# Keeping the hidden activations of a quantized FFN in float32 and quantizing them in pieces of 512 columns

## The chip, the cores and the metric

The kernel runs on all 8 cores of one Trainium2 chip. Each core runs the same program on its own part of the data: the batch has four sequences of 4096 tokens, and two cores share a sequence. No core waits for another. The metric is the time of one execution in device microseconds (us), taken from the slowest core.

## What is computed

A hybrid layer: attention over the whole sequence, a quantized feed-forward network (FFN), windowed attention, and the same FFN again, each with a residual. The change touches the FFN alone. Cut to that:

```python
def act_quant(x):
    scale = 127.0 / clip(max(abs(x), axis=-1), EPS, None)
    return clip(round(x * scale), -128, 127), scale
def qlinear(x, w, b):                     # wq holds -1, 0 or 1
    xq, sx = act_quant(x); wq, sw = weight_quant(w)
    return xq @ wq.T / (sx * sw) + b
def ffn(x):                               # dim 1024, hidden 4096
    h = qlinear(layernorm(x), w1, b1)
    h = gelu(h)
    return qlinear(h, w2, b2)
x = x + ffn(layernorm(x))                 # twice, with other layers between
```

Every activation row is scaled by its own largest magnitude. So the second product can't start on a row before all 4096 hidden values of it are known.

## The kernel before

A core keeps 24 tiles of 128 tokens as float32 in SBUF (`x_buf`). The FFN is built by `emit_ffn`, which is called twice: for all 24 tiles (called FFN one below) and, near the end of the program, for the core's own 16 (FFN two). Both weights have been quantized before and lie in HBM as bf16. `emit_ffn` has two halves, with a barrier before each, at which every engine waits for every semaphore.

**The first half** holds the quantized `w1` in SBUF (`w1qr`) and runs over the tiles. VectorE and ScalarE compute the layer norm (L1202 to L1245), VectorE finds the largest magnitude of a row (L1246) and its reciprocals. ScalarE scales the tile into `zp` (L1261). VectorE rounds in six operations (L1271 to L1276), each of which the next waits for. TensorE transposes the result (L1288), and the row of scales (L1291). ScalarE copies both out of PSUM (L1301, L1302). TensorE multiplies in eight groups of 512 columns (L1319, L1323). ScalarE applies Gelu to each group and writes `hbf` (L1336). SyncE's queue stores `hbf` to `hq_sp` in HBM. The ScalarE instruction of the next tile's Square (L1209) stands behind the last Gelu in ScalarE's program. VectorE's row sum of the next tile (L1202) needs nothing of this tile's Gelu and runs early.

**The second half** holds the quantized `w2` (`w2qr`), and SyncE's queue loads the hidden tile from `hq_sp` into `hld`, two tiles in turn. For each tile the program of every engine is written in this order:

- VectorE finds the largest magnitude over 4096 columns (L1389) and forms the scales (L1391 to L1398).
- Four times, for a quarter of 1024 columns: ScalarE scales it into `zp` (L1410), then VectorE rounds it (L1418 to L1423) and writes it back over `hld`. There is one `zp`, so ScalarE's next quarter waits for VectorE's last operation.
- TensorE transposes the four quarters (L1438, with the scales at L1442 for the first), ScalarE copies them out (L1452, L1454). In ScalarE's program all four copies stand behind all four scalings.
- TensorE multiplies in two groups of 32 products (L1470, L1474). Before each group it waits on the tokens of all 33 loads of `w2` and `b2`, in every tile.
- VectorE adds the result into `x_buf` (L1484). The next tile's search for the largest magnitude stands behind this in VectorE's program.

A Python helper `vlink` gives an operation of VectorE a semaphore increment and makes the engine wait for it. `WTOK` is a wait for a DMA. `emit_wt_transpose`, the attention stages and the quantization of the weights are untouched.

Of the kernel before, what the change touches and what calls it, by code (L numbers as in the profile page):

```python
# [8 lines left out]
F32 = mybir.dt.float32  # L9
# [93 lines left out]
def build_program():  # L103
# [48 lines left out]
    hq_sp = dscr("hq_sp", [NT_PROC * 128, DHID])  # L152
# [5 lines left out]
    with contextlib.ExitStack() as TOP:  # L158
# [993 lines left out]

        def emit_ffn(tiles, tag):
            emit_barrier()
            with contextlib.ExitStack() as PF:
# [7 lines left out]
                ybf = EF(nc.sbuf_tensor("ybf_%s" % tag, [128, D], BF16))  # L1163
# [3 lines left out]
                hbf = EF(nc.sbuf_tensor("hbf_%s" % tag, [128, DHID], BF16))  # L1167
                zp = EF(nc.sbuf_tensor("zp_%s" % tag, [128, D], F32))
                ip_ = EF(nc.sbuf_tensor("ip_%s" % tag, [128, D], I32))
                wp_ = EF(nc.sbuf_tensor("wp_%s" % tag, [128, D], F32))  # L1170
# [16 lines left out]
                ck_x5, ck_st5, ck_sq5, ck_ch5, ck_s25, ck_R5 = {}, {}, {}, {}, {}, {}  # L1187
                ck_ap5, ck_am5, ck_sx5, ck_qx5, ck_tx5, ck_ex5, ck_zx5 = {}, {}, {}, {}, {}, {}, {}
                ck_m15, ck_g5, ck_ah5, ck_sh5, ck_qh5, ck_th5, ck_eh5, ck_sp5 = {}, {}, {}, {}, {}, {}, {}, {}

                for ti, t_ in enumerate(tiles):
# [45 lines left out]
                    def _(v, ti=ti, st=st, xa=xa, bb=bb):  # L1237
                        v.wait_ge(SEM["ac"], ck_s25[ti])
                        if ti >= 1:
                            v.wait_ge(SEM["ac"], ck_zx5[ti - 1])  # L1240
# [4 lines left out]
                        vlink(v, v.tensor_tensor(ybf[:], yf[:], betr[:], ALU.add))  # L1245
                        vlink(v, v.reduce_max(st[:, 14:15], ybf[:],  # L1246
# [9 lines left out]
                    @block.scalar  # L1256
                    def _(s, ti=ti, st=st, bb=bb):
                        s.wait_ge(SEM["ve"], ck_sx5[ti])
                        if ti >= 1:
                            s.wait_ge(SEM["ve"], ck_qx5[ti - 1])  # L1260
                        ins = s.activation(zp[:], ybf[:], AF.Copy,  # L1261
                                           scale=st[:, 15:16], bias=128.5)
                        INC(ins, "ac")
                        ck_zx5[ti] = mark("ac")

                    @block.vector
                    def _(v, ti=ti, bb=bb):
                        v.wait_ge(SEM["ac"], ck_zx5[ti])
                        if ti >= 1:
                            v.wait_ge(SEM["pe"], ck_tx5[ti - 1])  # L1270
                        vlink(v, v.tensor_copy(ip_[:, 0:D], zp[:]))  # L1271
                        vlink(v, v.tensor_copy(wp_[:], ip_[:, 0:D]))
                        vlink(v, v.tensor_tensor(zp[:], zp[:], wp_[:], ALU.subtract))
                        vlink(v, v.scalar_tensor_tensor(wp_[:], zp[:], 1.0, wp_[:], ALU.is_ge, ALU.add))
                        vlink(v, v.scalar_tensor_tensor(wp_[:], zp[:], 0.0, wp_[:], ALU.is_ge, ALU.add))
                        ins = v.tensor_scalar(xqb[:], wp_[:], 129.0, None,  # L1276
                                              ALU.subtract)
                        INC(ins, "ve")
                        ck_qx5[ti] = mark("ve")

                    @block.tensor
                    def _(t, ti=ti, bb=bb):
                        t.wait_ge(SEM["ve"], ck_qx5[ti])
# [24 lines left out]
                    for sl in range(8):  # L1308
# [23 lines left out]
                        def _(s, ti=ti, sl=sl, bb=bb, bank=bank):  # L1332
# [6 lines left out]
                            ck_g5[ti].append(mark("ac"))  # L1339

# [8 lines left out]
            with contextlib.ExitStack() as PF2:  # L1349
# [3 lines left out]
                hld = EF(nc.sbuf_tensor("hld_%s" % tag, [128, 2 * DHID], BF16))  # L1353
                hqi = EF(nc.sbuf_tensor("hqi2_%s" % tag, [128, DHID], BF16))
                zp = EF(nc.sbuf_tensor("zp2_%s" % tag, [128, D], F32))
                ip_ = EF(nc.sbuf_tensor("ip2_%s" % tag, [128, D], I32))
                wp_ = EF(nc.sbuf_tensor("wp2_%s" % tag, [128, D], F32))
# [15 lines left out]
                ck_ah2, ck_zq2, ck_vq2, ck_tq2b, ck_eq2 = {}, {}, {}, {}, {}  # L1373
                for ti, t_ in enumerate(tiles):
                    bb = ti % 2

                    @block.sync
                    def _(sync, ti=ti, t_=t_, bb=bb):
                        if ti >= 2:
                            sync.wait_ge(SEM["pe"], ck_tq2b[(ti - 2, 3)])  # L1380
                        ck_hx[ti] = DMA(sync, "sy", hld[:, bb * DHID:(bb + 1) * DHID],
                                        hq_sp.rearrange("(n p) c -> p n c", p=128)[:, t_, :])

                    @block.vector
                    def _(v, ti=ti, bb=bb):
                        WTOK(v, ck_hx[ti])
# [15 lines left out]
                    for qtr in range(4):  # L1402
                        @block.scalar
                        def _(s, ti=ti, bb=bb, qtr=qtr):
                            s.wait_ge(SEM["ve"], ck_ah2[ti])
                            if qtr > 0:
                                s.wait_ge(SEM["ve"], ck_vq2[(ti, qtr - 1)])
                            elif ti >= 1:
                                s.wait_ge(SEM["ve"], ck_vq2[(ti - 1, 3)])
                            ins = s.activation(zp[:], hld[:, bb * DHID + qtr * D: bb * DHID + (qtr + 1) * D],  # L1410
                                               AF.Copy, scale=st2[:, bb * 4 + 1:bb * 4 + 2], bias=128.5)
                            INC(ins, "ac")
                            ck_zq2[(ti, qtr)] = mark("ac")

                        @block.vector
                        def _(v, ti=ti, bb=bb, qtr=qtr):
                            v.wait_ge(SEM["ac"], ck_zq2[(ti, qtr)])
                            vlink(v, v.tensor_copy(ip_[:], zp[:]))  # L1418
                            vlink(v, v.tensor_copy(wp_[:], ip_[:]))
                            vlink(v, v.tensor_tensor(zp[:], zp[:], wp_[:], ALU.subtract))  # L1420
                            vlink(v, v.scalar_tensor_tensor(wp_[:], zp[:], 1.0, wp_[:], ALU.is_ge, ALU.add))  # L1421
                            vlink(v, v.scalar_tensor_tensor(wp_[:], zp[:], 0.0, wp_[:], ALU.is_ge, ALU.add))
                            ins = v.tensor_scalar(hld[:, bb * DHID + qtr * D: bb * DHID + (qtr + 1) * D],  # L1423
                                                  wp_[:], 129.0, None, ALU.subtract)
                            INC(ins, "ve")
                            ck_vq2[(ti, qtr)] = mark("ve")

                    for g in range(4):
                        @block.tensor
                        def _(t, ti=ti, bb=bb, g=g):  # L1430
                            t.wait_ge(SEM["ve"], ck_vq2[(ti, g)])
# [5 lines left out]
                            for j in range(8):  # L1437
                                ins = t.transpose(bank[:, j * 128:(j + 1) * 128],  # L1438
                                                  hld[:, bb * DHID + g * D + j * 128: bb * DHID + g * D + (j + 1) * 128],
# [8 lines left out]
                        def _(s, ti=ti, g=g):  # L1448
# [9 lines left out]

                    ck_m25[ti] = []
# [757 lines left out]
```

## Time and profile before

| | |
|---|---|
| median of 3 runs | 19508.94 us (19501.98 to 19516.47) |
| the profiled execution's own time | 19517.83 us |
| span of its slowest core, core 2 | 19516.3 us |
| first half of FFN one, from its first Square to the barrier | 11032.6 to about 12176 us |
| second half of FFN one | 12215.2 to about 13831 us |
| the two halves of FFN two | 17610 to about 18376 us, 18413.8 to about 19492 us |
| busy over the span | TensorE 32%, VectorE 19%, ScalarE 46% |

The span is the time from the first to the last instruction of the core in the trace; the execution's own time is 1.5 us more. The eight cores end within 28 us of each other.

### The profile page before, as it was taken

To read this page: it belongs to the slowest core of one execution; us is meant where nothing else is said; L and a number is where in the kernel's file an instruction comes from. 1 tells how busy PE (TensorE), PEld (TensorE's weight loads), DVE (VectorE), ACT (ScalarE), POOL (GpSimd) and SP (SyncE) were. 2 spreads that over 40 slices of the span, in tenths; PEclk is the share of its full clock that TensorE was granted. 3 is DMA by queue.
4 is the path that set the end of the run, shared out by engine and by line. 5 is a ranking of instruction groups with operands and counts; after the bars stand their busy time and mean duration, and the time that the engine had idled before them with its cause. 6 is when DMAs were issued, how large, how long until landed. Compare 5 with 4: busy or idle time off the path is not lost.

```text
span 19516.3 us, 89012 instructions; the slowest of 8 cores (19488.6 to 19516.3 us)
## 1 busy us (share of the span) xinstructions
PE 6197.0 (32%) x20646; PEld 1947.9 (10%) x20902; DVE 3677.1 (19%) x4979; ACT 8898.3 (46%) x9905; POOL 66.1 (0%) x112
## 2 busy tenths in 40 slices
PE   2332333333333333333320244233333222233333
PEld 1111000000000000000000011111111000001111
DVE  1112100000000000000033322444211211112244
ACT  4444455555555555555512354222465344444422
POOL 0000000000000000000000000000000000000000
PEclk7665555555555555555555566666665555556666
DMA  2211000000000000000031100000111000001100
GB/s 42 27 30 33 23 0 6 0 6 0 6 0 6 0 6 0 6 0 0 10 111 47 60 23 31 27 15 15 25 20 22 10 9 9 13 5 38 41 15 28
DMA packets 314815, 376.30 MB, mean 19 GB/s; under 512 B 250561, under 2 KB 255842, under 8 KB 297826
## 3 DMA queue, kind: packets, MB, share of 16 engines
q1 hardware_dynamic: 301106, 345.35, 6.3%
q0 software_dynamic: 13232, 25.23, 0.7%
q8 instruction: 221, 3.62, 0.1%
q14 instruction: 256, 2.10, 0.0%
HBM read 279.60 MB, written 109.81 MB: 20 GB/s over the span
## 4 chain that ended last, share of the span: by engine, by line
ACT 37%; PE 29%; DVE 17%; issue 9%; DMA 6%; ACTq 1%; DVEq 1%; SPq 0%; another core or an unknown queue 0%; POOL 0%; POOLq 0%
ACT L824 10%; ACT PT L824 5%; PE ps L842 5%; ACT PT L826 5%; PE ps L810 4%; PE ps L1319 3%; PE ps L844 3%; PE ps L1470 3%; ACT L1942 3%; PE ps L478 2%; DMA wld<-w 2%; ACT PT L1942 1%; DMA xt<-x_full 1%; PE ps L1990 1%; DVE wp_f L1421 1%
## 5 line engine op out<-in xcount | busy, mean ns | idle before, releaser
L824 ACT ACT_TABLE_LOAD x1536 | 1970.7, 1283 | 2922.3 <-PE ps L811 2922.3
L842 PE MATMUL ps<-PT,vhp 128*65 128x512 bf16 x1536 | 931.4, 606 | 4470.0 <-ACT PT L826 4470.0
L860 DVE RECIPROCAL recs<-ps 1x512 f32<-1x512 f32 x48 | 160.9, 3352 | 6856.7 <-PE ps L844 6856.7
L1410 ACT ACT_TABLE_LOAD x160 | 205.3, 1283 | 1935.7 <-DVE st_f L1398 1160.2
L824 ACT ACTIVATE PT<-ps,bmat 128x512 bf16<-128x512 f32 x1536 | 1055.5, 687 | 18.4
L826 ACT ACTIVATE PT<-ps,bmat 128x512 bf16<-128x512 f32 x1536 | 1045.3, 681 | 0.0
L810 PE MATMUL ps<-qhp,khp 64*128 64x512 bf16 x1536 | 925.7, 603 | 142.6 <-ACT rbc L885 127.4
L844 PE MATMUL ps<-PT,vhp 128*65 128x512 bf16 x1536 | 969.6, 631 | 0.0
L811 PE MATMUL ps<-qhp,khp 64*128 64x512 bf16 x1536 | 931.6, 607 | 0.0
L1942 ACT ACT_TABLE_LOAD x384 | 492.7, 1283 | 692.1 <-PE ps L1921 676.9
L1470 PE MATMUL ps<-w2qr_f,hqi_f 128*128 128x512 bf16 x2482 | 646.2, 419 | 259.6 <-issue 238.4
L842 PEld LDWEIGHTS ps<-PT,vhp 128*65 128x65 bf16 x1536 | 201.4, 131 | 5203.5 <-issue 5203.5
L1319 PE MATMUL ps<-w1qr_f,xqf_f 128*128 128x512 bf16 x2496 | 675.7, 415 | 120.3 <-ACT strow_f L1302 116.8
L1438 PE MATMUL ps<-ident_bf,hld_f 128*128 128x128 bf16 x1280 | 161.9, 307 | 1674.4 <-DVE hld_f L1423 1163.7
L1990 PE MATMUL ps<-PT,vbuf 128*65 128x512 bf16 x384 | 232.9, 607 | 1133.0 <-DVE PT L1957 571.6
L1336 ACT ACT_TABLE_LOAD x320 | 410.6, 1283 | 235.0 <-PE ps L1323 234.8
L1957 DVE TENSOR_TENSOR PT<-PT,wmk 128x512 bf16<-128x512 bf16 x448 | 190.6, 425 | 1613.6 <-ACT PT L1942 1183.1
L478 PE MATMUL ps<-qkvWp,xf 128*128 128x512 bf16 x1360 | 423.0, 466 | 174.2 <-ACT xf L462 172.1
L452 PE MATMUL ps<-ident_bf,xln 128*128 128x128 bf16 x448 | 56.6, 306 | 1052.7 <-DVE xln L437 1052.7
L1288 PE MATMUL ps<-ident_bf,xqb_f 128*128 128x128 bf16 x320 | 40.5, 306 | 1042.0 <-DVE xqb_f L1276 1042.0
L1120 PE MATMUL ps<-ident_bf,wqt 128*128 128x128 bf16 x512 | 63.5, 307 | 925.0 <-DVE wqt L1103 899.2
L1470 PEld LDWEIGHTS ps<-w2qr_f,hqi_f 128*128 128x128 bf16 x2560 | 265.5, 106 | 621.0 <-issue 389.4
(335 smaller groups left out, 10889.5 us busy)
## 6 DMA issues: line engine op xcount, KB each, us to landing
hq_sp<-hbf_f SPq DMA_DIRECT2D x40, 1024.0 KB, 3.8
hld_f<-hq_sp SPq DMA_DIRECT2D x40, 1024.0 KB, 4.9
wld<-w SPq DMA_DIRECT2D x64, 512.0 KB, 3.9
wld<-w SPq DMA_DIRECT2D x16, 2048.0 KB, 8.9
xt<-x_full SPq DMA_DIRECT2D x32, 512.0 KB, 7.5
w1qr_f<-w1q_sp SPq DMA_DIRECT2D x16, 1024.0 KB, 18.5
w2qr_f<-w2q_sp SPq DMA_DIRECT2D x64, 256.0 KB, 5.1
xt<-x_proc SPq DMA_DIRECT2D x24, 512.0 KB, 4.3
```

Source lines behind the costliest of these rows:

```text
L478: t.matmul(bank[:, 0:512], xf2[:, b * D + c * 128: b * D + (c + 1) * 128], qkvWp[:, c * 3072 + sl * 512:(c * 3072) + (sl + 1) * 512], star ...
L810: t.matmul(PS[bp * 2][:, 0:512], kB[0:64, :], qA, start=True, stop=True)
L811: ins = t.matmul(PS[bp * 2 + 1][:, 0:512], kB[64:128, :], qB, start=True, stop=True, tile_position=(64, 0))
L824: s.activation(PT[:, slA * 512:(slA + 1) * 512], PS[bp * 2][:, 0:512], AF.Exp, bias=bmat[:, 2 * hp:2 * hp + 1], scale=0.125)
L826: ins = s.activation(PT[:, slB * 512:(slB + 1) * 512], PS[bp * 2 + 1][:, 0:512], AF.Exp, bias=bmat[:, 2 * hp + 1:2 * hp + 2], scale=0.125)
L842: t.matmul(PS[pvb][0:65, 0:512], vA, PT[:, slA * 512:(slA + 1) * 512], start=(kb == 0), stop=(kb == NKB - 1))
L844: ins = t.matmul(PS[pvb + 1][0:65, 0:512], vB, PT[:, slB * 512:(slB + 1) * 512], start=(kb == 0), stop=(kb == NKB - 1))
L1319: t.matmul(bank[:, 0:512], xqf[:, c * 128:(c + 1) * 128], w1qr[:, c * DHID + sl * 512: c * DHID + (sl + 1) * 512], start=(c == 0), stop=False)
L1336: ins = s.activation(hbf[:, sl * 512:(sl + 1) * 512], bank[:, 0:512], AF.Gelu, scale=st[:, 5:6])
L1470: t.matmul(bank[:, 0:512], hqi[:, c * 128:(c + 1) * 128], w2qr[:, c * D + half * 512: c * D + (half + 1) * 512], start=(c == 0), stop=False)
L1942: ins = s.activation(PT7[:, slA * 512:(slA + 1) * 512], PS[bp * 2][:, 0:512], AF.Exp, bias=bmat_b[:, 8 + u:9 + u], scale=scale7)
L1990: ins = t.matmul(PS[pvb][0:65, 0:512], vv, PT7[:, slA * 512:(slA + 1) * 512], start=(ki == 0), stop=(ki == nk - 1))
```

## The change

`hbf`, `hq_sp` and `hld` become float32. In the first half the bf16 copy `ybf` goes, and the float32 `yf` is used in its place. A new table `shtab_g` takes the largest magnitude of each hidden row: VectorE now finds it in the first half from `hbf`, after the last Gelu of a tile, and the second half only copies it. The six rounding operations and the scaling before them work on 512 columns, in both halves, so `zp`, `ip_` and `wp_` are half as wide. In the second half `hld` holds two quarters (1024 columns each) and not two tiles, loads come by the quarter, and the rounded quarter goes to a new bf16 tile `hqq`, one quarter wide. The transposition of a quarter and its copy out of PSUM are written directly behind its rounding, in all engines' programs. The waits for the constants and the weights are taken once, on VectorE before the first tile, and leave the later tiles' VectorE code and all of TensorE's.

```diff
-    hq_sp = dscr("hq_sp", [NT_PROC * 128, DHID])
+    hq_sp = dscr("hq_sp", [NT_PROC * 128, DHID], F32)
...
+        shtab_g = E(nc.sbuf_tensor("shtab_g", [128, 32], F32))
...
-                hbf = EF(nc.sbuf_tensor("hbf_%s" % tag, [128, DHID], BF16))
-                zp = EF(nc.sbuf_tensor("zp_%s" % tag, [128, D], F32))
+                hbf = EF(nc.sbuf_tensor("hbf_%s" % tag, [128, DHID], F32))
+                zp = EF(nc.sbuf_tensor("zp_%s" % tag, [128, 512], F32))
...
-                        for tk in tok_c:
-                            WTOK(v, tk)
+                        if ti == 0:
+                            for tk in tok_c:
+                                WTOK(v, tk)
...
-                        vlink(v, v.tensor_tensor(ybf[:], yf[:], betr[:], ALU.add))
-                        vlink(v, v.reduce_max(st[:, 14:15], ybf[:],
+                        vlink(v, v.tensor_tensor(yf[:], yf[:], betr[:], ALU.add))
+                        vlink(v, v.reduce_max(st[:, 14:15], yf[:],
...
+                    for sub in range(2):
+                        @block.scalar
+                        def _(s, ti=ti, st=st, sub=sub):
+                            s.wait_ge(SEM["ve"], ck_sx5[ti])
+                            if sub == 1:
+                                s.wait_ge(SEM["ve"], ck_qx5[(ti, 0)])
+                            elif ti >= 1:
+                                s.wait_ge(SEM["ve"], ck_qx5[(ti - 1, 1)])
+                            ins = s.activation(zp[:], yf[:, sub * 512:(sub + 1) * 512],
+                                               AF.Copy, scale=st[:, 15:16], bias=128.5)
...
+                        @block.vector
+                        def _(v, ti=ti, sub=sub):
+                            v.wait_ge(SEM["ac"], ck_zx5[(ti, sub)])
+                            if sub == 0 and ti >= 1:
+                                v.wait_ge(SEM["pe"], ck_tx5[ti - 1])
...
+                            ins = v.tensor_scalar(xqb[:, sub * 512:(sub + 1) * 512], wp_[:],
+                                                  129.0, None, ALU.subtract)
...
+                                s.wait_ge(SEM["ve"], ck_hm5[ti - 1])
...
+                    @block.vector
+                    def _(v, ti=ti):
+                        v.wait_ge(SEM["ac"], ck_g5[ti][7])
+                        ins = v.reduce_max(shtab_g[:, ti:ti + 1], hbf[:],
+                                           AX.X, apply_absolute_value=True)
...
-                hld = EF(nc.sbuf_tensor("hld_%s" % tag, [128, 2 * DHID], BF16))
+                hld = EF(nc.sbuf_tensor("hld_%s" % tag, [128, 2 * D], F32))
+                hqq = EF(nc.sbuf_tensor("hqq_%s" % tag, [128, D], BF16))
...
+                def emit_qload(ti, t_, qtr):
+                    @block.sync
+                    def _(sync, ti=ti, t_=t_, qtr=qtr):
+                        prev = ck_zq2.get((ti, qtr - 2, 1)) if qtr >= 2 else (
+                            ck_zq2.get((ti - 1, qtr + 2, 1)) if ti >= 1 else None)
+                        if prev:
+                            sync.wait_ge(SEM["ac"], prev)
+                        ck_hx[(ti, qtr)] = DMA(
...
-                        vlink(v, v.reduce_max(st2[:, bb * 4:bb * 4 + 1], hld[:, bb * DHID:(bb + 1) * DHID],
-                                              AX.X, apply_absolute_value=True))
+                        vlink(v, v.tensor_copy(st2[:, bb * 4:bb * 4 + 1], shtab_g[:, ti:ti + 1]))
...
+                        for sub in range(2):
+                            @block.scalar
+                            def _(s, ti=ti, bb=bb, qtr=qtr, sub=sub):
+                                s.wait_ge(SEM["ve"], ck_ah2[ti])
+                                WTOK(s, ck_hx[(ti, qtr)])
...
+                            @block.vector
+                            def _(v, ti=ti, bb=bb, qtr=qtr, sub=sub):
...
-                    for g in range(4):
                         @block.tensor
-                        def _(t, ti=ti, bb=bb, g=g):
-                            t.wait_ge(SEM["ve"], ck_vq2[(ti, g)])
+                        def _(t, ti=ti, bb=bb, g=qtr):
+                            t.wait_ge(SEM["ve"], ck_vq2[(ti, g, 1)])
...
-                            for tk in tok_c2:
-                                WTOK(t, tk)
```

## Rows read from the trace of the kernel before

**Rows 1.** The profile's chain that ended last, share of the span by engine:

```profile
ACT 37%; PE 29%; DVE 17%; issue 9%; DMA 6%; ACTq 1%; DVEq 1%; SPq 0%; another core or an unknown queue 0%; POOL 0%; POOLq 0%
```

**Rows 2.** Windows: second half of FFN one; length, busy PE, PEld, DVE, ACT, POOL; PEclk, DMA:

```profile
12215.20:13831.00 1615.80, 503.36 (x2329) 239.88 (x2376) 709.60 (x768) 457.33 (x408) 0.00 (x0) 0.62 0.04 15
```

**Rows 3.** Timeline, second half, FFN one, first and last tile: start, length, engine:

```profile
12215.20 4.42 DVE L1389 TENSOR_REDUCE st_f<-hld_f 128x1 f32<-128x4096 bf16 x1 [65.36 <-DMA hld_f<-hq_sp]
...
13762.90 4.41 DVE L1389 TENSOR_REDUCE st_f<-hld_f 128x1 f32<-128x4096 bf16 x1
```

**Rows 4.** Timeline, second half, one tile's start and first quarter:

```profile
12349.76 4.41 DVE L1389 TENSOR_REDUCE st_f<-hld_f 128x1 f32<-128x4096 bf16 x1
...
12355.62 1.28 ACT L1410 ACT_TABLE_LOAD   x1 [28.44 <-DVE st_f L1398]
...
12358.17 0.69 DVE L1418 CAST ip_f<-zp_f 128x1024 int32<-128x1024 f32 x1 [2.68 <-ACT zp_f L1410]
...
12364.54 1.28 ACT L1410 ACT_TABLE_LOAD   x1 [6.47 <-DVE hld_f L1423]
```

**Rows 5.** Timeline, the same tile's last quarter, products and successor:

```profile
12390.47 0.69 DVE L1423 TENSOR_SCALAR hld_f<-wp_f 128x1024 bf16<-128x1024 f32 x1
...
12393.81 1.01 ACT L1452 COPY hqi_f<-ps 128x1024 bf16<-128x1024 bf16 x1
...
12398.62 1.86 PE L1470 MATMUL ps<-w2qr_f,hqi_f 128*128 128x512 bf16 x4 [6.19 <-issue]
...
12416.06 4.41 DVE L1389 TENSOR_REDUCE st_f<-hld_f 128x1 f32<-128x4096 bf16 x1
```

**Rows 6.** Timeline, second half, the last tile, behind which nothing is loaded:

```profile
13811.83 3.57 PE L1470 MATMUL ps<-w2qr_f,hqi_f 128*128 128x512 bf16 x8 [6.27 <-issue]
```

**Rows 7.** Timeline, first half, one tile from the last Gelu to its products:

```profile
11219.40 0.69 ACT L1336 ACTIVATE hbf_f<-ps,stat_f 128x512 bf16<-128x512 f32 x1
11220.10 1.28 ACT L1209 ACT_TABLE_LOAD   x1
...
11233.08 1.28 ACT L1261 ACT_TABLE_LOAD   x1 [6.69 <-DVE stat_f L1252]
...
11235.69 0.69 DVE L1271 CAST ip_f<-zp_f 128x1024 int32<-128x1024 f32 x1 [2.75 <-ACT zp_f L1261]
...
11241.27 0.69 DVE L1276 TENSOR_SCALAR xqb_f<-wp_f 128x1024 bf16<-128x1024 f32 x1
...
11245.79 0.25 ACT L1302 CAST strow_f<-ps 1x128 bf16<-1x128 f32 x1
...
11246.29 3.57 PE L1319 MATMUL ps<-w1qr_f,xqf_f 128*128 128x512 bf16 x8 [2.85 <-ACT strow_f L1302]
```

**Rows 8.** Groups by line and shape, whole span: busy us, mean ns, idle before:

```profile
L1410 ACT ACT_TABLE_LOAD x160 | 205.3, 1283 | 1935.7 <-DVE st_f L1398 1160.2 <-DVE hld_f L1423 775.5
L1083 ACT ACTIVATE zq<-wld,sacc 128x1024 f32<-128x1024 f32 x32 | 36.8, 1149 | 0.4
L1083 ACT ACTIVATE zq<-wld,sacc 128x4096 f32<-128x4096 f32 x8 | 29.7, 3709 | 0.1
L1095 DVE CAST iq<-zq 128x4096 int32<-128x4096 f32 x8 | 18.4, 2295 | 217.3 <-ACT zq L1083 217.3
L1097 DVE TENSOR_TENSOR zq<-zq,wq 128x1024 f32<-128x1024 f32 x32 | 39.2, 1225 | 3.3
L1097 DVE TENSOR_TENSOR zq<-zq,wq 128x4096 f32<-128x4096 f32 x8 | 35.4, 4425 | 0.8
L1009 DVE TENSOR_REDUCE sacc<-wld 128x1 f32<-128x4096 f32 x8 | 35.4, 4420 | 19.7 <-DMA wld<-w 19.7
L1202 DVE TENSOR_REDUCE stat_f<-x_buf 128x1 f32<-128x1024 f32 x40 | 48.8, 1220 | 89.2 <-DMA w1qr_f<-w1q_sp 79.2 <-DVE xqb_f L1276 9.8
```

**Rows 9.** DMA issues, KB each, median us from issue to landing:

```profile
hld_f<-hq_sp SPq DMA_DIRECT2D x40, 1024.0 KB, 4.9
...
wld<-w SPq DMA_DIRECT2D x16, 2048.0 KB, 8.9
```

More of the change, by code:

```diff
@@ L1254, in _ @@
                         ck_sx5[ti] = mark("ve")
[L1256 to L1279, printed above, removed]
+                    for sub in range(2):
[8 more added lines that the diff above has]
+                                               AF.Copy, scale=st[:, 15:16], bias=128.5)
+                            INC(ins, "ac")
+                            ck_zx5[(ti, sub)] = mark("ac")
+                        @block.vector
[3 more added lines that the diff above has]
+                                v.wait_ge(SEM["pe"], ck_tx5[ti - 1])
+                            vlink(v, v.tensor_copy(ip_[:], zp[:]))
+                            vlink(v, v.tensor_copy(wp_[:], ip_[:]))
+                            vlink(v, v.tensor_tensor(zp[:], zp[:], wp_[:], ALU.subtract))
+                            vlink(v, v.scalar_tensor_tensor(wp_[:], zp[:], 1.0, wp_[:], ALU.is_ge, ALU.add))
+                            vlink(v, v.scalar_tensor_tensor(wp_[:], zp[:], 0.0, wp_[:], ALU.is_ge, ALU.add))
+                            ins = v.tensor_scalar(xqb[:, sub * 512:(sub + 1) * 512], wp_[:],
+                                                  129.0, None, ALU.subtract)
+                            INC(ins, "ve")
+                            ck_qx5[(ti, sub)] = mark("ve")
@@ L1281, in _ @@
                     @block.tensor
-                    def _(t, ti=ti, bb=bb):
-                        t.wait_ge(SEM["ve"], ck_qx5[ti])
+                    def _(t, ti=ti, st=st, bb=bb):
+                        t.wait_ge(SEM["ve"], ck_qx5[(ti, 1)])
                         if ti >= 2:
@@ L1373, in emit_ffn @@
                 ck_ah2, ck_zq2, ck_vq2, ck_tq2b, ck_eq2 = {}, {}, {}, {}, {}
+                def emit_qload(ti, t_, qtr):
[6 more added lines that the diff above has]
+                        ck_hx[(ti, qtr)] = DMA(
+                            sync, "sy", hld[:, (qtr % 2) * D:(qtr % 2 + 1) * D],
+                            hq_sp.rearrange("(n p) c -> p n c", p=128)[
+                                :, t_, qtr * D:(qtr + 1) * D])
                 for ti, t_ in enumerate(tiles):
                     bb = ti % 2
[L1377 to L1382, printed above, removed]
+                    emit_qload(ti, t_, 0)
+                    emit_qload(ti, t_, 1)
                     @block.vector
                     def _(v, ti=ti, bb=bb):
-                        WTOK(v, ck_hx[ti])
                         if ti >= 2:
                             v.wait_ge(SEM["ve"], ck_r25[ti - 2])
-                        vlink(v, v.reduce_max(st2[:, bb * 4:bb * 4 + 1], hld[:, bb * DHID:(bb + 1) * DHID],
-                                              AX.X, apply_absolute_value=True))
+                        if ti == 0:
+                            for tk in tok_c2:
+                                WTOK(v, tk)
+                        vlink(v, v.tensor_copy(st2[:, bb * 4:bb * 4 + 1], shtab_g[:, ti:ti + 1]))
                         vlink(v, v.tensor_scalar(st2[:, bb * 4:bb * 4 + 1], st2[:, bb * 4:bb * 4 + 1],
@@ L1402, in emit_ffn @@
                     for qtr in range(4):
[L1403 to L1426, printed above, removed]
@@ L1428, in emit_ffn @@
-                    for g in range(4):
+                        for sub in range(2):
[3 more added lines that the diff above has]
+                                WTOK(s, ck_hx[(ti, qtr)])
+                                prev = ck_vq2.get((ti, qtr, sub - 1)) if sub > 0 else (
+                                    ck_vq2.get((ti, qtr - 1, 1)) if qtr > 0 else (
+                                        ck_vq2.get((ti - 1, 3, 1)) if ti >= 1 else None))
+                                if prev:
+                                    s.wait_ge(SEM["ve"], prev)
+                                ins = s.activation(
+                                    zp[:],
+                                    hld[:, (qtr % 2) * D + sub * 512: (qtr % 2) * D + (sub + 1) * 512],
+                                    AF.Copy, scale=st2[:, bb * 4 + 1:bb * 4 + 2], bias=128.5)
+                                INC(ins, "ac")
+                                ck_zq2[(ti, qtr, sub)] = mark("ac")
+                            @block.vector
+                            def _(v, ti=ti, bb=bb, qtr=qtr, sub=sub):
+                                v.wait_ge(SEM["ac"], ck_zq2[(ti, qtr, sub)])
+                                if sub == 0:
+                                    prev = ck_tq2b.get((ti, qtr - 1)) if qtr > 0 else (
+                                        ck_tq2b.get((ti - 1, 3)) if ti >= 1 else None)
+                                    if prev:
+                                        v.wait_ge(SEM["pe"], prev)
+                                vlink(v, v.tensor_copy(ip_[:], zp[:]))
+                                vlink(v, v.tensor_copy(wp_[:], ip_[:]))
+                                vlink(v, v.tensor_tensor(zp[:], zp[:], wp_[:], ALU.subtract))
+                                vlink(v, v.scalar_tensor_tensor(wp_[:], zp[:], 1.0, wp_[:], ALU.is_ge, ALU.add))
+                                vlink(v, v.scalar_tensor_tensor(wp_[:], zp[:], 0.0, wp_[:], ALU.is_ge, ALU.add))
+                                ins = v.tensor_scalar(hqq[:, sub * 512:(sub + 1) * 512],
+                                                      wp_[:], 129.0, None, ALU.subtract)
+                                INC(ins, "ve")
+                                ck_vq2[(ti, qtr, sub)] = mark("ve")
@@ L1447, in _ @@
                         @block.scalar
-                        def _(s, ti=ti, g=g):
+                        def _(s, ti=ti, g=qtr):
                             s.wait_ge(SEM["pe"], ck_tq2b[(ti, g)])
@@ L1457, in _ @@
                             ck_eq2[(ti, g)] = mark("ac")
+                        if qtr + 2 < 4:
+                            emit_qload(ti, t_, qtr + 2)
                     ck_m25[ti] = []
```

25 lines of the change are left out of this document (13 added, 12 removed).

## Prediction

> **What bounds the kernel now.** I read the page's chain first, then the rows grouped by line, then the timeline of one tile in each half of the FFN. The chain is spread over ScalarE, TensorE and VectorE [rows 1], so no engine is full; what counts is the order in which they wait for each other. In the second half of FFN one ScalarE is busy 457 us of 1616, VectorE 710 and TensorE's matmuls 503 [rows 2]. These add up to 1670, about the stretch itself: the engines take turns.
>
> The timeline shows why. One tile runs from the search for the largest magnitude (L1389) at 12349.76 to the next tile's at 12416.06, 66.30 us [rows 4, 5]. Inside it nothing of another tile is done, because the residual addition waits for the products and the next search stands behind it on VectorE. So I can walk the tile like a single thread. Search 4.41; five small operations to the first scaling, 1.45, or 0.29 each with its link [rows 4]; four quarters of 8.92 (12355.62 to 12364.54) [rows 4]; from the end of the last rounding (12391.16) over the transposition to the end of its copy (12394.82), 3.66; 3.80 us in which TensorE does nothing; then the products and the addition, 21.24 us to the next search (12394.82 to 12416.06) less those 3.80 [rows 5]. The first to the last tile's search gives a mean period of (13762.90 - 12215.20) / 23 = 67.29 [rows 3], so the tile shown is a short one by 1.0.
>
> The first half is a chain too: the Square of the next tile (its table load at 11220.10) starts as the last Gelu ends (11220.09) [rows 7]. Only VectorE's row sum (1.22) [rows 8] is done early, in the shade of the products. There are 24 + 16 = 40 tiles, each through both halves; the attention stages aren't touched. All of the effect is therefore 40 times what a tile's chain gains or loses.
>
> **The change, part by part.** The sizes of 512 columns come from pairs of rows at 1024 and 4096 [rows 8]. ScalarE's scaling: (3709 - 1149) / 3072 = 0.833 ns a column, so 512 columns take 1149 - 427 = 722 ns. VectorE's two-input operations: (4425 - 1225) / 3072 = 1.042, so 692 ns. Its casts and one-input operations: 694 at 1024 columns [rows 4] and 2295 at 4096 [rows 8], 0.521 a column, so 427 ns. Half the columns is far from half the time.
>
> *Halves of a quarter.* Before: 2.55 from the table load's start to the first cast, and 6.37 from there to the next table load, of which 3 x 0.694 + 3 x 1.225 = 5.76 are operations and 0.61 links [rows 4]. After, for each half: 2.55 - 0.43 = 2.12, and 3 x 0.427 + 3 x 0.692 + 0.61 = 3.97, together 6.09. Each quarter also gets a second, already satisfied wait on VectorE; the first half of the FFN has one there now, and its load to cast takes 2.61 and not 2.55 [rows 7]. A quarter is then 12.24, which is 3.32 more. Second half: 4 x 3.32 = **+13.28** a tile. First half: 8.88 now (11233.08 to 11241.96) [rows 7]; then 2.18 + 3.97 + 2.12 + 3.88 = 12.15, **+3.27** a tile. Nothing hides this: there is one `zp`, and each scaling waits for the rounding before it.
>
> A table load of 1283 ns is in each of these halves. There are 160 loads for 160 scalings now, three in four of them behind another Copy scaling [rows 8, 4], so I count 200 new ones. The Trainium skill, page "ScalarE: Activation LUTs", section "Table sets: the hidden batching unit", says that a load is paid when the set changes, and that copy is in every set. By that rule none of the 200 would be there, and the sum below would be 258 us smaller. The trace doesn't agree: Copy follows Copy and the load is there each time.
>
> *Transposition beside its quarter.* Before, the first three quarters' transpositions lay in the shade of VectorE, and their copies either there or in front of the fourth's; only the last one's 3.66 shows. After, ScalarE's copy of quarter q stands ahead of its scaling of quarter q+1, and waits for the transposition, which waits for the rounding. So each of three quarters adds 3.66 in place of a hop of 0.09 and 0.02 more: 3 x 3.59 = **+10.77**. The first one carries the scales as well: the same step with them takes 4.08 (11241.96 to 11246.04) in the first half [rows 7], **+0.42**.
>
> *The search moves.* In the second half 4.41 with its link becomes one small operation of 0.29: **-4.22**. In the first half it stands behind the last Gelu and ahead of the row sum of the next tile, and Square waits for that sum. So both lie bare: 4.42 [rows 8] + 1.22 [rows 8] + some 0.27 for hops between engines (0.1 each, as in rows 4), **+5.91** in 38 tiles. float32 instead of bf16 costs the search nothing, 4.42 against 4.41 [rows 8, 4].
>
> *The waits.* TensorE starts its products 3.80 us after the copy, in the first half 0.25 after it [rows 5, 7]. The difference, 3.55, I give to the 33 waits for the weights' loads, all long satisfied. A load for a later tile starts at this point too, but it isn't the cause: in the last tile, behind which nothing is loaded, TensorE's idle time is the same (6.27 against 6.19) [rows 6, 5]. Without the waits: **-3.55**. If the cause were another, it would be 0. VectorE's 11 waits per tile in the first half go too; there they lay in the shade.
>
> *float32.* ScalarE's and VectorE's rates above are those of float32 already, and TensorE still reads bf16. A stored tile is 2 MB: such a transfer lands in 8.9 us, 1 MB in 4.9 [rows 9]. The next Gelu, 30 us later, waits for it in neither case. At the two barriers it adds about 4 us each; the first tile of a second half starts some 2.5 sooner, since its load is smaller and the small operations fit under it. Together +3.
>
> **The sum.** Second half 13.28 + 10.77 + 0.42 - 4.22 - 3.55 = 16.70, x 40 = 668. First half 3.27 x 40 + 5.91 x 38 = 131 + 225 = 356. Ends +3. In all +1027 us on the profiled execution's own 19517.8, which is 9 above the median of the runs; on the median it is 19508.9 + 1027 = **20536 us**, 5.3% slower.
>
> **Bounds.** TensorE's clock: after its idle time the products start 0.45 us apart (8 in 3.57) and later go twice as fast, at 2.4 and not 1.2 GHz; over the second half the granted clock is 0.62 [rows 2, 5, 6]. How many are slow differs by tile, which is the 1.0 between this tile and the mean. The new period shifts this by at most about that, either way, in both halves: -80 to +80. Steps between rows at 512: 0.1 us a half, 400 halves, -40 to +40. The waits: 0 to +142. Moving the row sum may cost less where it overlaps with the search's end: -20.
>
> **Rivals.**
> 1. *The 3.80 us before the products aren't the waits* but something that stays. For it: the profile calls it issue and not a wait. Against it: the first half, without such waits, lacks it. 20536 + 142 = 20678.
> 2. *No table load at a scaling that follows another Copy.* Each of the 200 new ones would save its 1.29: 258 less, 20278. Against it: 160 loads for 160 scalings [rows 8]. This is the rule of the Trainium skill's page named above.
> 3. *Late loads.* A quarter's load is issued when the scaling two quarters earlier is done, so it has a rounding, a transposition and a whole quarter, 3.97 + 3.66 + 12.24 + 3.66 = 23.5 us, and 0.5 MB lands within the 4.9 of 1 MB [rows 9]. Only if eight cores with twice the bytes took over 23.5 would it show; each us beyond costs 160. At 25: some 20780.
> 4. *Faster.* One mechanism: the second half-scaling and the transpositions slide under VectorE's work. Then a second-half tile has eight roundings of 3.97 behind one load to cast, 31.8 + 2.1 against 35.7; with -4.22 and -3.55 it is 9.6 shorter, -384. The first half has +225 and 2.18 + 3.97 + 3.88 = 10.03 against 8.88, +46. With the ends, -110: 19399. It decides as soon as halving and interleaving cost under 0.4 us a quarter (311 saved less 228, over 200 quarters), where I count 3.3 and more. Against it: the one `zp` and ScalarE's order of program forbid it.
>
> **Chances.** The forecast 0.86, rival 1 0.06, rival 2 0.03, rival 3 0.03, rival 4 0.02. About 0.2%, 39 us, is what a measurement of this kernel can tell from no change. Slower 0.97, same 0.01, faster 0.02. The forecast's own range is 20536 with its bounds at either side, 20420 to 20640; rival 1 widens it to 20680, and rivals 2 to 4 stay out.
>
> **What would show it.** In the changed profile: a second-half tile of about 84 us where it is 67.3; table loads at the second-half scaling 320 and at the first-half one 80; ScalarE at the copy out of PSUM directly followed by the next load; TensorE starting its products about 0.25 us after the last copy; Square's table load 5.9 us behind the last Gelu, with VectorE's 4.42 and 1.22 in the gap. The prediction is wrong if the loads don't double, if scalings wait for DMA, or if the gap before the products stays.

## The result, and the profile after

The changed kernel takes 20541.46 us (median of 8 runs, 20531.11 to 20608.75). The kernel before took 19513.90 beside it. The ratio is 1.053, with a 95% interval of 1.0519 to 1.0542: 5.3% slower, 20536 forecast. The profiled execution took 20551.59 us, its slowest core 20550.1.

The page's chain that ended last, by engine, is as spread as before [rows 1]:

```profile
ACT 38%; PE 29%; DVE 17%; issue 9%; DMA 5%; ACTq 1%; DVEq 1%; SPq 0%; POOL 0%; POOLq 0%
```

The first and last tile of the second half of FFN one, in the timeline, answer to [rows 3]. The search is gone from there, so the small copy marks the tile's start:

```profile
12430.02 0.15 DVE L1413 COPY st_f<-shtab_g 128x1 f32<-128x1 f32 x1 [32.72 <-DMA hld_f<-hq_sp]
...
14364.38 0.14 DVE L1413 COPY st_f<-shtab_g 128x1 f32<-128x1 f32 x1
```

(14364.38 - 12430.02) / 23 = 84.10 us a tile; it was 67.29. The window over that half, with columns as in [rows 2]:

```profile
12430.00:14450.00 2020.00, 509.47 (x2376) 239.85 (x2376) 699.20 (x1344) 608.67 (x600) 0.00 (x0) 0.59 0.08 25
```

VectorE is busy 699 us where it was 710. It does no more work than before: the search has left, and the halves' fixed costs nearly fill its place. ScalarE's 457 became 609, almost all of it table loads and the second scaling's fixed cost. TensorE has the same work. The stretch grew by 404 us, of which 151 are more work on ScalarE and the rest is work that lay side by side before and now lies end to end.

One tile's first two quarters in the timeline, to be set beside [rows 4]:

```profile
13021.15 1.28 ACT L1436 ACT_TABLE_LOAD   x1 [20.96 <-DVE st_f L1421]
13022.45 0.72 ACT L1436 ACTIVATE zp_f<-hld_f,st_f 128x512 f32<-128x512 f32 x1
13023.34 0.43 DVE L1451 CAST ip_f<-zp_f 128x512 int32<-128x512 f32 x1 [2.37 <-ACT zp_f L1436]
...
13027.31 1.28 ACT L1436 ACT_TABLE_LOAD   x1 [4.14 <-DVE hqq_f L1456]
...
13033.57 1.01 PE L1470 MATMUL ps<-ident_bf,hqq_f 128*128 128x128 bf16 x8 [15.51 <-DVE hqq_f L1456]
...
13036.22 1.01 ACT L1484 COPY hqi_f<-ps 128x1024 bf16<-128x1024 bf16 x1
...
13037.40 1.28 ACT L1436 ACT_TABLE_LOAD   x1
...
13052.18 1.01 ACT L1484 COPY hqi_f<-ps 128x1024 bf16<-128x1024 bf16 x1
13053.21 1.28 ACT L1436 ACT_TABLE_LOAD   x1
```

The first half-scaling to the second: 6.16 us (6.09 forecast, and 0.06 for the wait that stands in the first of them). The first quarter, with the scales: 16.25. The second: 53.21 - 37.40 = 15.81, forecast 12.24 + 3.59 = 15.83. The load at 13053.21 starts 0.02 us behind its copy: in ScalarE's program it stands right behind it.

The last copy and the products of that tile, beside [rows 5]; TensorE's idle time before its first product was 6.19 and is 2.64:

```profile
13084.16 1.01 ACT L1484 COPY hqi_f<-ps 128x1024 bf16<-128x1024 bf16 x1
13085.42 8.46 PE L1503 MATMUL ps<-w2qr_f,hqi_f 128*128 128x512 bf16 x32 [2.64 <-ACT hqi_f L1484]
```

And one tile of the first half, beside [rows 7], from the last Gelu to the end of rounding:

```profile
11827.29 0.69 ACT L1342 ACTIVATE hbf_f<-ps,stat_f 128x512 f32<-128x512 f32 x1
11828.08 4.42 DVE L1350 TENSOR_REDUCE shtab_g<-hbf_f 128x1 f32<-128x4096 f32 x1 [26.57 <-ACT hbf_f L1342]
...
11832.42 1.21 DVE L1204 TENSOR_REDUCE stat_f<-x_buf 128x1 f32<-128x1024 f32 x1
11833.70 1.28 ACT L1211 ACT_TABLE_LOAD   x1 [5.72 <-DVE stat_f L1204]
...
11846.66 1.28 ACT L1266 ACT_TABLE_LOAD   x1 [6.68 <-DVE stat_f L1254]
...
11858.37 0.43 DVE L1281 TENSOR_SCALAR xqb_f<-wp_f 128x512 bf16<-128x512 f32 x1
```

Square's table load starts 5.72 us behind the Gelu's end; it was 0.01. Scaling and rounding take 11858.80 - 11846.66 = 12.14 (8.88 before, 12.15 forecast). The groups by line show the table loads and the operations at 512 columns. Their times had been interpolated, 722 ns for the scaling and 427 and 692 for VectorE's:

```profile
L1436 ACT ACT_TABLE_LOAD x320 | 410.6, 1283 | 1513.8 <-DVE st_f L1421 809.3 <-DVE hqq_f L1456 663.3 <-DMA hld_f<-hq_sp 39.0
L1436 ACT ACTIVATE zp_f<-hld_f,st_f 128x512 f32<-128x512 f32 x320 | 230.8, 721 | 3.8
L1454 DVE SCALAR_TENSOR_TENSOR wp_f<-zp_f,wp_f 128x512 f32<-128x512 f32 x320 | 221.6, 692 | 34.9 <-DVE zp_f L1453 1.8
...
L1456 DVE TENSOR_SCALAR hqq_f<-wp_f 128x512 bf16<-128x512 f32 x320 | 136.6, 427 | 35.7 <-DVE wp_f L1455 2.3
...
L1266 ACT ACT_TABLE_LOAD x80 | 102.6, 1283 | 433.6 <-DVE stat_f L1254 267.9 <-DVE xqb_f L1281 165.6
```

The two profiled executions differ by 1034 us. Of this the two FFN calls, each from its first row sum to its last addition, have 1008; the other 26 lie in stages that the change doesn't touch. The slowest core of the changed kernel reached FFN one at 11038.8 us and that of the kernel before at 11030.0. The eight cores of one execution differ by more than that: 10980 to 11039 in the changed kernel, 10996 to 11030 in the one before.

### The profile page after: what moved, and what is told of

Read it like the earlier page. It is cut to its first block, busy times and chain, and to the rows that moved or that the text cites. A ratio compares the mean times of both kernels' runs of the same rounds, so it can differ in the third digit from the quotient of the medians.

```text
span 20550.1 us, 90392 instructions; the slowest of 8 cores (20476.9 to 20550.1 us)
## 1 busy us (share of the span) xinstructions
PE 6264.0 (30%) x20902; PEld 1950.2 (9%) x20902; DVE 3870.8 (19%) x6219; ACT 9212.4 (45%) x10305; POOL 66.1 (0%) x112
## 4 chain that ended last, share of the span: by engine, by line
ACT 38%; PE 29%; DVE 17%; issue 9%; DMA 5%; ACTq 1%; DVEq 1%; SPq 0%; POOL 0%; POOLq 0%
ACT L824 10%; ACT PT L824 5%; PE ps L842 5%; ACT PT L826 4%; PE ps L810 4%; PE ps L1324 3%; PE ps L844 3%; PE ps L1503 3%; ACT L1975 2%; PE ps L478 2%; ACT L1436 2%; DMA wld<-w 1%; ACT PT L1975 1%; DMA xt<-x_full 1%; ACT zp_f L1436 1%
## 5 line engine op out<-in xcount | busy, mean ns | idle before, releaser
L824 ACT ACT_TABLE_LOAD x1536 | 1970.7, 1283 | 2922.4 <-PE ps L811 2922.4
L1436 ACT ACT_TABLE_LOAD x320 | 410.6, 1283 | 1513.8 <-DVE st_f L1421 809.3
L1470 PE MATMUL ps<-ident_bf,hqq_f 128*128 128x128 bf16 x1280 | 161.9, 307 | 2486.4 <-DVE hqq_f L1456 2380.5
L1975 ACT ACT_TABLE_LOAD x384 | 492.7, 1283 | 694.8 <-PE ps L1954 694.8
L1484 ACT ACT_TABLE_LOAD x160 | 205.3, 1283 | 866.8 <-PE ps L1470 641.8
L1342 ACT ACT_TABLE_LOAD x320 | 410.6, 1283 | 229.0 <-PE ps L1328 227.9
L1350 DVE TENSOR_REDUCE shtab_g<-hbf_f 128x1 f32<-128x4096 f32 x40 | 176.8, 4420 | 1030.2 <-ACT hbf_f L1342 1030.2
```

The source lines that it names most:

```text
L824: s.activation(PT[:, slA * 512:(slA + 1) * 512], PS[bp * 2][:, 0:512], AF.Exp, bias=bmat[:, 2 * hp:2 * hp + 1], scale=0.125)
L1342: ins = s.activation(hbf[:, sl * 512:(sl + 1) * 512], bank[:, 0:512], AF.Gelu, scale=st[:, 5:6])
L1436: ins = s.activation(zp[:], hld[:, (qtr % 2) * D + sub * 512: (qtr % 2) * D + (sub + 1) * 512], AF.Copy, scale=st2[:, bb * 4 + 1:bb * 4 + ...
L1975: ins = s.activation(PT7[:, slA * 512:(slA + 1) * 512], PS[bp * 2][:, 0:512], AF.Exp, bias=bmat_b[:, 8 + u:9 + u], scale=scale7)
```

## The experiments

Each kernel was timed beside the kernel before on its own chip, and ratios are to that. 1.0% is 195 us.

**The waits, put back (`a_waits`) and taken out alone (`b_once`).**

```diff
                             t.wait_ge(SEM["ac"], ck_eq2[(ti, 3)])
+                            for tk in tok_c2:
+                                WTOK(t, tk)
```

> The changed kernel with one thing put back: TensorE again waits on the 33 loads of w2 and b2 before each group of products, in every tile. My theory: these satisfied waits are the 3.55 us between the last copy and the products, so 40 tiles cost 40 x 3.55 = +142 us: 20541 + 142 = 20683 us, and TensorE's idle time before a tile's first product goes from 2.64 to about 6.2 us. Rival: the gap came from something else in the kernel before (the load issued at that point, or a slow start of the products); then the time stays at 20541 and the idle time at 2.64.

1.0592 (1.0576 to 1.0608), 20665.21 us. TensorE's idle time before a tile's first product, by groups, is 250.3 / 40 = 6.26 us:

```profile
L1505 PE MATMUL ps<-w2qr_f,hqi_f 128*128 128x512 bf16 x2560 | 654.1, 420 | 250.3 <-issue 250.3
```

The mean from one tile's addition to the next goes from 84.14 to 87.70, 3.56 more. `b_once` is the same cut in the kernel before, where only the first tile's first group waits:

```diff
-                            for tk in tok_c2:
-                                WTOK(t, tk)
+                            if ti == 0 and half == 0:
+                                for tk in tok_c2:
+                                    WTOK(t, tk)
```

> The kernel before with only TensorE's waits for w2 and b2 taken once instead of before each group of every tile. The waits put back in the changed kernel cost 124 us, so this should win 124 to 142: 19509 - 133 = 19376 us. Rival, there they cost time only because the products started sooner; here nothing: 19509.

0.994 (0.9926 to 0.9953), 19371.29 us, 120 less than the kernel before beside it; the mean from addition to addition is 63.68 where it was 67.34, 3.66 less. The gap was the waits. 3.6 us for 33 of them is 0.11 us each. Over both FFN calls the traces have 142 us more in `a_waits` and 144 less in `b_once`, the 40 x 3.6 expected; the median times say 124 and 120, and their intervals reach 174 and 144.

**The order (`a_order`).** The transpositions of all four quarters go behind all half-scalings, with `hqq` four quarters wide:

```diff
-                hqq = EF(nc.sbuf_tensor("hqq_%s" % tag, [128, D], BF16))
+                hqq = EF(nc.sbuf_tensor("hqq_%s" % tag, [128, DHID], BF16))
...
                         if qtr + 2 < 4:
                             emit_qload(ti, t_, qtr + 2)
+
+                    for qtr in range(4):
                         @block.tensor
```

> The changed kernel, but the transpositions and copies of a tile's four quarters again stand behind all eight half-scalings, with a rounded tile four quarters wide. My theory: three quarters give back 3.59 us and the first one's scales 0.42, 11.2 a tile; but the four copies now trail the last scaling by 2.58 + 3 x 2.31 = 9.5 us where rounding and the last transposition and copy took 3.97 + 3.66 = 7.6, so 1.9 of it goes again: 9.3 x 40 = -372, 20169 us. Rival, the copies are hidden in full: -448, 20093. Rival, the transpositions lay beside other work in the changed kernel too: 20541.

1.0336 (1.0321 to 1.0351), 20165.04 us, 376 less than the change where 372 were expected. The mean from addition to addition is 75.08, 9.06 less than with the change's order. The copies show what kept it from 11.2, since their table loads have next to no idle time before them (2.9 us in all, where it was 866.8): they run one behind the other and trail the last scaling.

```profile
L1485 ACT ACT_TABLE_LOAD x160 | 205.3, 1283 | 2.9
```

**Whole quarters in the second half (`a_full`).**

```diff
-                zp = EF(nc.sbuf_tensor("zp2_%s" % tag, [128, 512], F32))
+                zp = EF(nc.sbuf_tensor("zp2_%s" % tag, [128, D], F32))
...
-                        for sub in range(2):
+                        for sub in (1,):
```

> The changed kernel, but its second half scales and rounds whole quarters of 1024 columns (the first half of the FFN still works on 512). My theory: 3.32 us a quarter come back, 13.28 x 40 = -531: 20010 us, with 160 table loads at the scaling and a quarter's period of 12.5 us in place of 15.8. Rival, the halves overlap enough that the count of columns sets the time: under -100, 20441 or more.

1.027 (1.0253 to 1.0287), 20036.47 us: 505 less than the change where 531 were expected. A quarter in the timeline is 12740.00 - 12727.43 = 12.57 us:

```profile
12727.43 1.28 ACT L1436 ACT_TABLE_LOAD   x1
...
12740.00 1.28 ACT L1436 ACT_TABLE_LOAD   x1
```

**float32 (`a_bf16`, `a_bf16_2`, `a_again`).** `hbf`, `hq_sp` and `hld` are bf16 again, all else as changed.

```diff
-    hq_sp = dscr("hq_sp", [NT_PROC * 128, DHID], F32)
+    hq_sp = dscr("hq_sp", [NT_PROC * 128, DHID])
```

> The changed kernel with the hidden values in bf16 again (hbf, hq_sp, hld), so stores and loads carry half the bytes; all else as changed. My theory: float32 costs nothing inside the tiles and about 4 us at each of the two barriers: 20541 - 8 = 20533 us. Rival, twice the bytes on all cores slow the loads or the other engines: more than 40 us come back, 20500 or less.

1.0512 (1.0497 to 1.0526) on one chip, against 1.053 on another: this said too little, so the pair ran together.

> The changed kernel as it is, once more, so that the bf16 version next to it is compared on one chip. 1.053 times the kernel before, as measured.

> The changed kernel with bf16 hidden values again, beside the changed kernel on the same chip. Its first run was 1.0512 times the kernel before on another chip, which left 0 to 60 us open. Theory: 8 us at the barriers, so within 20 us of the changed kernel. Rival, float32 costs by its bytes: 40 us or more under it.

1.0518 (1.0502 to 1.0533) with float32, 1.0521 (1.0505 to 1.0536) with bf16; 20517.83 and 20519.88 us. The total times show no cost of float32; the 8 us that I had put at the barriers are below what they resolve. The traces do show something of that size. Inside FFN one's second half a tile takes 84.14 us with float32 and 84.13 with bf16, but the two FFN calls together take 5689 us in `a_again` and 5683 in `a_bf16_2` (mean of the eight cores). It lies at the barriers: from the last Gelu of a first half to the first scaling of the second it is 39.1 and 39.4 us with float32, 36.8 and 35.3 with bf16.

**The search alone (`b_search`).** The kernel before, with the search behind the last Gelu and a copy in its old place.

```diff
+                    @block.vector
+                    def _(v, ti=ti):
+                        v.wait_ge(SEM["ac"], ck_g5[ti][7])
+                        ins = v.reduce_max(shtab_g[:, ti:ti + 1], hbf[:],
+                                           AX.X, apply_absolute_value=True)
```

> The kernel before with one part of the change: the search for the largest magnitude over 4096 hidden values (still bf16) moves from the second half to the end of each tile of the first, and a small copy takes its place. My theory: the second half wins 4.22 x 40 = 169 us, the first loses 5.91 x 38 = 225, because the row sum of the next tile then lies bare too: +56 us, 19509 + 56 = 19565. Rival, a moved operation costs what it saves, 4.4 against 4.4: +0 to +10, 19515.

1.0025 (1.0015 to 1.0034), 19536.55 us: 45 more than the kernel before. In the first half the mean from Square to Square goes from 47.68 to 53.40 (+5.72); in the second the mean tile goes from 67.34 to 63.18 (-4.16). 5.72 x 38 - 4.16 x 40 = +51. A search that changes place is paid in its new place with its own length plus the row sum that it pushes out of the shade, and gives back only its own length in the old one.

**One body per engine (`a_merge`, `b_merge`).** The same instructions and waits in the same order. A small recorder collects what each engine's bodies emit and replays it in one body at the end of each half:

```diff
         def emit_ffn(tiles, tag):
             emit_barrier()
+            block = _Merged()
...
+                block.flush()
```

> The changed kernel with the same instructions and waits in the same order, but each engine's code of one half of the FFN is emitted as one body and not as many small ones with branches between. If a table load is placed once per body at the first activation and else only when the set changes, the second half loses 12 loads of 1.29 us a tile (8 at scalings, 4 at copies out of PSUM), 619 us in all, and the first half about 5 on its chain (Square, two scalings, the copy, the last Gelu), 258: 20541 - 877 = 19664 us. Rival, a load stands before an activation after every wait, whatever the body: 20541, with the count of loads as before.

1.0066 (1.0051 to 1.0081), 19639.32 us: 902 less than the change, 877 expected. All FFN loads together are now 82; the changed kernel has 1000 of them (320 Gelu, 320 and 80 at scalings, 160 and 40 copies, 40 Square, 40 square roots). That is one load for each of ScalarE's bodies, 13 a tile in the first half and 12 in the second:

```profile
L1188 ACT ACT_TABLE_LOAD x82 | 105.2, 1283 | 473.8 <-DVE stat_f L1188 223.2 <-PE ps L1188 176.0 <-DVE st_f L1188 37.7
```

In the timeline of a second-half tile (all replayed lines carry one line number), a scaling follows a copy directly, and then the rounding:

```profile
12506.02 1.01 ACT L1188 COPY hqi_f<-ps 128x1024 bf16<-128x1024 bf16 x1 [5.34 <-PE ps L1188]
12506.93 0.73 ACT L1188 ACTIVATE zp_f<-hld_f,st_f 128x512 f32<-128x512 f32 x1
12507.83 0.43 DVE L1188 CAST ip_f<-zp_f 128x512 int32<-128x512 f32 x1 [3.17 <-ACT zp_f L1188]
```

The mean tile there is 68.26 us, 15.9 less for 12 loads, 1.32 each. The merged kernel has no branches between its bodies either, on any engine, so the 1.32 include whatever branches cost; 12 loads of 1.283 are 15.4 of the 15.9. In the first half two loads a tile are left, where the function changes to Gelu and to the square root:

```profile
11516.12 1.28 ACT L1188 ACT_TABLE_LOAD   x1 [4.55 <-PE ps L1188]
...
11517.41 0.69 ACT L1188 ACTIVATE hbf_f<-ps,stat_f 128x512 f32<-128x512 f32 x1
...
11541.83 1.28 ACT L1188 ACT_TABLE_LOAD   x1 [2.25 <-DVE stat_f L1188]
11543.12 0.30 ACT L1188 ACTIVATE stat_f<-stat_f 128x1 f32<-128x1 f32 x2
```

> The kernel before with each engine's code of an FFN half emitted as one body. The loads on its chain go: in the second half four at the scalings and the last copy's, in the first Square, the scaling, the copy and the last Gelu, 5 + 4 = 9 a tile of 1.29 us, 464 in all: 1.0 - 464 / 19500 = 0.976 of the kernel before, about 19040 us. Rival, loads that came with the transposition interleaved in the changed kernel were the only bare ones: under 100 us.

0.9771 (0.9757 to 0.9786), 19066.47 us, 440 less than the kernel before beside it, 464 expected. So loads lay on the chain before the change too; the change put more of them there.

**A version beyond both (`b_over`, `b_best`).** From the kernel before: the waits once, and the addition of a tile written behind the rounding of the next.

```diff
+                    if ti >= 1:
+                        emit_resid(ti - 1, tiles[ti - 1])
+
                     for g in range(4):
                         @block.tensor
```

> The kernel before with the waits taken once and the residual addition of a tile behind the rounding of the next, in its many small bodies. VectorE's chain: 5.97 + 4 x 8.92 + 1.45 = 43.1 us a tile against 67.3, 40 tiles, 40 given back at the ends: -928, about 18570 us. Rival, the copies on ScalarE, with a table load each, trail the last scaling by 9.5 us and then hold the next tile's first scaling: 45 and more a tile, 18650.

0.9524 (0.9508 to 0.954), 18580.94 us. The mean from search to search is 42.9 us (43.1 expected). With one body per engine as well:

> A version from what the runs point to: the kernel before, with the waits taken once, each engine's code of an FFN half emitted as one body, and in the second half VectorE's residual addition of a tile written behind the rounding of the next tile, so that products and rounding lie side by side. Theory, VectorE's chain sets the period: search and small operations 5.97, four quarters without their table loads 4 x 7.63, addition 1.45, together 37.9 us where it was 67.3, -1176, with about 40 given back at the ends; the first half loses four loads on its chain, -206: 18170 us. Rival, ScalarE's four copies behind the last scaling hold back the next tile's scaling, or TensorE is slowed by the interleaving: a period of 45 and 18450.

0.9308 (0.9294 to 0.9322), 18137.02 us, 7% under the kernel before. Two searches in the timeline, 12492.52 and 12530.23, are 37.71 us apart, the mean over both calls is 37.9, as expected, and VectorE is never without work between its last rounding, the addition and the next search:

```profile
12528.12 0.69 DVE L1186 TENSOR_SCALAR hld_f<-wp_f 128x1024 bf16<-128x1024 f32 x1
12528.73 1.40 DVE L1186 SCALAR_TENSOR_TENSOR x_buf<-ps,st_f,x_buf 128x512 f32<-128x512 f32 x2
...
12530.23 4.42 DVE L1186 TENSOR_REDUCE st_f<-hld_f 128x1 f32<-128x4096 bf16 x1
...
12531.46 8.67 PE L1186 MATMUL ps<-w2qr_f,hqi_f 128*128 128x512 bf16 x32 [1.35 <-ACT hqi_f L1186]
```

TensorE's products start here at 12531.46 beside the next tile's search. In both kernels of the comparison VectorE sat idle through them.

## Why the prediction was right, point by point

- **The tile is one chain.** Right, and the ground for all else. Each term came back within 0.8 us a tile, most within 0.2; `b_over` broke the chain at one place, the addition. With the waits taken once it won 926 us; the waits alone had won 120.
- **Halves of a quarter, +3.32 and +3.27.** `a_full` gave back 3.24 a quarter by its timeline (15.81 to 12.57) and 12.5 us a tile in the mean, where 13.28 was forecast. A tile's products take 17.45 us there in the mean, from the first one's start to the last one's end, where they take 16.95 in the changed kernel, because 13.2 of the 64 start 0.43 us apart, and not 10.8, and the others 0.22; that is 0.5 us of the difference. In the first half no run undid the halves alone. The rows of after have 12.14 for 8.88 there, and the growth from Square to Square less that of `b_search` leaves 8.95 - 5.72 = 3.23.
- **Transposition beside its quarter, +10.77 and +0.42.** `a_full`'s quarter of 12.57 less the 8.92 of before is 3.65, where 3.59 was forecast. `a_order` gave 9.06 where 9.3 was worked out for its own trailing copies.
- **The search.** -4.22 and +5.91 were forecast; `b_search` has -4.16 and +5.72, and the rows of after have 5.72 too. The 0.2 too much in the first half is the hop that I put between search and row sum, which in fact overlap by 0.08 us.
- **The waits, -3.55.** 3.56 when put back, 3.66 when taken out alone. Rival 1 falls.
- **Table loads.** 400 for 400 scalings, as counted, so rival 2 falls for this kernel. But my ground against it was too short. I read "Copy follows Copy and a load is there" as the page's rule failing. `a_merge` shows that the rule of the Trainium skill ("ScalarE: Activation LUTs", "Table sets: the hidden batching unit") holds inside one straight body: of 1000 loads 82 are left, two a tile in the first halves and one in each second half. In the many small bodies the count is one load per body. Why, no run shows; what sets the bodies apart is the branch between them. The same page's section "What ACT_TABLE_LOAD costs" gives 1.28 us for the load, which the traces have too (1283 ns), and 2.66 with a drain for a switch to a different set. The 12 loads a tile that `a_merge` removed from the second half cost 1.32 each, but Copy followed Copy there, so they don't bear on the drain. At the two changes of function that it kept, ScalarE had been idle for 4.55 and 2.25 us before the load and went on 0.01 us behind it, so a drain shows at neither. Whether one is paid where ScalarE comes to such a change straight from other work, these rows can't tell.
- **float32 and late loads.** Nothing inside the tiles, and about 6 us at the barriers in the traces where 8 was forecast. Rival 3 didn't come: the rows name a load as what a scaling waited for once in 320 times (39.0 us), at a first tile behind a barrier.
- **Rival 4** needed the halves and transpositions to slide under VectorE's work; in the rows of after each waits for the one before.
- **The sum.** Second half 16.81 a tile (16.70 forecast), first half by the mean from Square to Square 56.63 against 47.68, 8.95 (9.18). The FFN calls together grew by 1008 where the sum had 1027. Of the 19 us missing, about 13 are the first half's, which over both calls grew by 8.84 a tile and not 9.18. About 8 are the ends': the way from the last Gelu to the first scaling became 6.3 and 6.8 us shorter (46.6 and 46.4 to 40.3 and 39.6), where the search gone from it and the +3 make 5.4 for both together. The clock's share, bounded at 80, came to nothing in the second half: a tile's products take 16.94 us before and 16.95 after. That the total was met within 5 us has luck in it: 26 us of the profiled difference lie outside the FFN and fill the gap. The range of 20420 to 20640 doesn't follow from the bounds beside it, which added up give 20396 to 20656; the result lies inside both.

## What to carry to other kernels

Where engines take turns, walk one tile like a single thread and price an edit by what it puts on that walk: splitting an operation doubles all that doesn't shrink with its columns (here 3.24 us a quarter: a table load, links and fixed costs), and an operation that changes place saves its length in the old one and costs, in the new one, its length plus what it pushes out of the shade. Then look for the one instruction whose place in an engine's program keeps two tiles apart; moving the addition was worth some 800 us here (0.9524 against 0.994). Read what stands at the start of every block of code: a load or a wait repeated there is paid in each one that lies on the chain.

## What the runs showed of the hardware that I had not expected

- A satisfied semaphore wait isn't free when its engine has nothing queued: 3.6 us for 33 on TensorE, 0.11 each. The second group's 33 waits in each tile, behind 32 products, cost nothing to see: that group starts 0.32 us after the first group's bias product with them (12406.90 to 12407.22 in the kernel before) and without (13093.81 to 13094.13 in the changed one).
- The compiled program has a table load for each piece of straight code, needed or not: with one body per engine and half, 918 of the changed kernel's 1000 vanished and 902 us with them, and 718 of the 800 of the kernel before with 440 us.
- Transpositions are faster right behind products. In `b_best` eight that directly follow a tile's products take 0.62 us, and eight that come 9 us after TensorE last worked take 1.01. Rows of the timeline, and then the windows around the two, in which the granted clock (behind POOL's busy time) is 1.00 and 0.50, 2.4 and 1.2 GHz:

```profile
12510.08 0.62 PE L1186 MATMUL ps<-ident_bf,hld_f 128*128 128x128 bf16 x8
...
12523.63 1.01 PE L1186 MATMUL ps<-ident_bf,hld_f 128*128 128x128 bf16 x8 [9.14 <-ACT strow_f L1186]
```

```profile
12510.00:12510.70 0.70, 0.70 (x10) 0.49 (x9) 0.59 (x2) 0.00 (x0) 0.00 (x0) 1.00 0.00 0
12523.50:12524.70 1.20, 1.01 (x8) 0.78 (x8) 1.10 (x2) 0.89 (x1) 0.00 (x0) 0.50 0.00 0
```
